# One GpSimd power per step for two norms, and a later spread of the RMS factor

### What is the reference?

```python
x = x + gnn(layernorm(x), adj)        # first norm
x = x + moe(layernorm(x))             # second norm

def gnn(x, adj):
    agg = epsilon * x + einsum('bnm,bmd->bnd', adj, x)
    h = agg @ W1 + b1                                   # 128 -> 512
    h = silu(h * rsqrt(mean(h * h) + 1e-6) * rms_weight)  # the RMS factor
    return h @ W2 + b2                                  # 512 -> 128

def moe(x):                           # 8 experts, best 2 of each token
    top_w, top_i = top_k(x @ Wg + bg, 2)
    w = softmax(top_w)
    return sum_e w[e] * (gelu(x @ W1[e] + b1[e]) @ W2[e] + b2[e])

def layernorm(x):
    return (x - mean(x)) / sqrt(var(x) + 1e-5)
```

### What does the change do?

A mean square of group s+1 and a variance of group s-1 are put side by side in one buffer, and GpSimd raises both (128x8) in one instruction at the start of its step s, where the second norm's power stood; the power of the RMS factor by itself is kept for group 0 alone. The first norm's powers of the groups whose statistics fall in one step become one instruction too. ScalarE copies the second norm's result into the payload, and the dispatches wait for it. On TensorE the spread moves behind the first of four parts of the second layer, the quadratic form behind the third, and the sum of squares behind the aggregation; the sum of squares now waits for the ranks of group g-3 to be used (one group later than before), and the prefix for one mean square fewer. VectorE's list is reordered to match.

```diff
@@ -117,12 +117,14 @@
         mv1 = sb("mv1", [P, G * JT, 2])
         var1 = sb("var1", [P, G * JT])
         rstd1 = sb("rstd1", [P, G * JT])
-        var2 = sb("var2", [P, G * JT])
+
+        powers_in = sb("powers_in", [P, G + 1, 2, JT])
+        powers = sb("powers", [P, G + 1, 2, JT])
         xn = sb("xn", [P, 3, JT, P])
         agg = sb("agg", [P, 3, GROUP])
         prod = sb("prod", [P, GROUP])
-        mean_sq = sb("mean_sq", [P, G * JT])
-        rrms = sb("rrms", [P, G * JT])
+        mean_sq0 = sb("mean_sq0", [P, JT])
+        rrms0 = sb("rrms0", [P, JT])
         agg_r = sb("agg_r", [P, 2, GROUP])
         hidden = sb("hidden", [P, C, GROUP])
         payload = sb("payload", [P, G * JT, PAY])
@@ -250,6 +253,12 @@
         def cols(g):
             return slice(g * JT, (g + 1) * JT)
 
+        def mean_sq_of(g):
+            return powers_in[:, g - 1, 0, :] if g else mean_sq0[:]
+
+        def rrms_of(g, j):
+            return powers[:, g - 1, 0, j:j + 1] if g else rrms0[:, j:j + 1]
+
         def expert_of(engine, i):
             if i < EARLY:
                 place = early_expert[i:i + 1, 0:1]
@@ -365,20 +374,27 @@
             pool.affine_select(out=before[:], in_=before[:], compare_op=ALU.is_ge, fill=1.0,
                                base=0, pattern=[[-1, P]], channel_multiplier=1).then_inc(pool_consts, 1)
 
-            def pow_ln1(g):
-                pool.wait_ge(var1_ready, g + 1)
-                pool.tensor_tensor(rstd1[:, cols(g)], var1[:, cols(g)], neg_half[:],
-                                   ALU.pow).then_inc(rstd1_ready, 1)
-
-            def pow_ln2(g):
-                pool.wait_ge(var2_ready, g + 1)
-                pool.tensor_tensor(payload[:, cols(g), RSTD], var2[:, cols(g)], neg_half[:],
-                                   ALU.pow).then_inc(rstd2_ready, 1)
-
-            def pow_rms(g):
-                pool.wait_ge(ms_ready, g + 1)
-                pool.tensor_tensor(rrms[:, cols(g)], mean_sq[:, cols(g)], neg_half[:],
-                                   ALU.pow).then_inc(rrms_ready, 1)
+            def pow_ln1(groups):
+                first, last = groups[0], groups[-1]
+                pool.wait_ge(var1_ready, last + 1)
+                many = slice(first * JT, (last + 1) * JT)
+                pool.tensor_tensor(rstd1[:, many], var1[:, many], neg_half[:, 0:len(groups) * JT],
+                                   ALU.pow).then_inc(rstd1_ready, len(groups))
+
+            def pow_rms0():
+                pool.wait_ge(ms_ready, 1)
+                pool.tensor_tensor(rrms0[:], mean_sq0[:], neg_half[:, 0:JT], ALU.pow).then_inc(rrms_ready, 1)
+
+            def pow_step(s):
+
+                first, last = (0 if live(s + 1) else 1), (2 if live(s - 1) else 1)
+                if live(s + 1):
+                    pool.wait_ge(ms_ready, s + 2)
+                if live(s - 1):
+                    pool.wait_ge(var2_ready, s)
+                pool.tensor_tensor(powers[:, s, first:last, :], powers_in[:, s, first:last, :],
+                                   neg_half[:, 0:(last - first) * JT].rearrange("p (a j) -> p a j", j=JT),
+                                   ALU.pow).then_inc(powers_ready, 1)
 
             def dispatch(g, j, k):
                 if k == 1:
@@ -386,6 +402,7 @@
                 else:
                     signal = early_dispatched if g < EARLY_GROUPS else late_dispatched
                 pool.wait_ge(rows_ready, g + 1)
+                pool.wait_ge(rstd_stored, g + 1)
                 pool.indirect_dma_start(
                     rows[k], bass.IndirectOffsetOnAxis(row_idx[:, g, j * TOP_K + k:j * TOP_K + k + 1], 0),
                     payload[:, g * JT + j, 0:WID], None).then_inc(signal, 16)
@@ -408,18 +425,18 @@
                     pool.memset(pad_rows[:, TOKEN:TOKEN + 1].bitcast(I32), T)
                     pool.iota(payload[:, :, TOKEN].bitcast(I32), [[P, G * JT]], base=0,
                               channel_multiplier=1).then_inc(pool_consts, 1)
-                if live(s - 1):
-                    pow_ln2(s - 1)
+                if 0 <= s <= G:
+                    pow_step(s)
                 if live(s - 2):
                     dispatch(s - 2, 0, 0)
                     dispatch(s - 2, 1, 0)
                 if live(s - 3):
                     dispatch(s - 3, 0, 1)
                     dispatch(s - 3, 1, 1)
-                for g in STATS_AT.get(s, ()):
-                    pow_ln1(g)
-                if live(s + 2):
-                    pow_rms(s + 2)
+                if s in STATS_AT:
+                    pow_ln1(STATS_AT[s])
+                if s == -2:
+                    pow_rms0()
                 if live(s - 2):
                     dispatch(s - 2, 2, 0)
                     dispatch(s - 2, 3, 0)
@@ -489,17 +506,19 @@
 
             def sum_squares(g):
                 pe.wait_ge(prod_ready, g + 1)
-                after(pe, prefix_used, g - 3)
+                after(pe, prefix_used, g - 2)
                 for j in range(JT):
                     mm = pe.matmul(bank(SM_BANK, MS + j, 1), prod[:, j * P:(j + 1) * P], ones[:, 0:1],
                                    start=True, stop=True)
                 mm.then_inc(ms_done, 1)
 
             def spread(g):
-                pe.wait_ge(rrms_ready, g + 1)
+                if g == 0:
+                    pe.wait_ge(rrms_ready, 1)
+                else:
+                    pe.wait_ge(powers_ready, g)
                 for j in range(JT):
-                    mm = pe.transpose(bank(QR_BANK, j * P, P),
-                                      rrms[:, g * JT + j:g * JT + j + 1].to_broadcast([P, P]), ident[:])
+                    mm = pe.transpose(bank(QR_BANK, j * P, P), rrms_of(g, j).to_broadcast([P, P]), ident[:])
                 mm.then_inc(spread_done, 1)
 
             def first_layer(s, chunks):
@@ -527,7 +546,7 @@
 
             def prefix(g):
                 pe.wait_ge(chosen_ready, g + 1)
-                pe.wait_ge(ms_ready, min(g + 4, G))
+                pe.wait_ge(ms_ready, min(g + 3, G))
                 ch = chosen[:, g % 2, :]
                 W = JT * KE
                 pe.matmul(bank(SM_BANK, PR, W), before[:], ch, start=True, stop=False)
@@ -555,11 +574,7 @@
                 first_layer(s, (0, 1))
                 if s == 0:
                     quadratic(1)
-                elif live(s + 1):
-                    spread(s + 1)
                 first_layer(s, (2, 3))
-                if s > 0 and live(s + 2):
-                    quadratic(s + 2)
                 if s == 0:
                     pe.wait_ge(setup_dve, 9)
                 pe.wait_ge(xt_loaded[s], 16)
@@ -567,19 +582,23 @@
                 residual(s, 0)
                 residual(s, 1)
                 second_layer(s, 0)
+                if s > 0 and live(s + 1):
+                    spread(s + 1)
                 second_layer(s, 1)
                 if s == 0:
                     sum_squares(1)
-                elif live(s + 2):
-                    sum_squares(s + 2)
                 residual(s, 2)
                 second_layer(s, 2)
+                if s > 0 and live(s + 2):
+                    quadratic(s + 2)
                 residual(s, 3)
                 second_layer(s, 3).then_inc(l2_done, 1)
                 if live(s - 1):
                     prefix(s - 1)
                 if live(s + 3):
                     aggregate(s + 3)
+                if s > 0 and live(s + 2):
+                    sum_squares(s + 2)
                 if s == 0:
 
                     spread(1)
@@ -659,6 +678,8 @@
 
             def tanh(g):
                 act.wait_ge(gap_ready, g + 1)
+                act.wait_ge(powers_ready, g + 2)
+                act.copy(payload[:, cols(g), RSTD], powers[:, g + 1, 1, :]).then_inc(rstd_stored, 1)
                 act.activation(half_tanh[:, cols(g)], gap[:, cols(g)], ACT.Tanh, scale=0.5).then_inc(tanh_ready, 1)
 
             def copy_agg(g):
@@ -753,7 +774,7 @@
 
             def mean_square(g):
                 dve.wait_ge(ms_done, g + 1)
-                dve.tensor_scalar(mean_sq[:, cols(g)], ps[:, SM_BANK, MS:MS + JT], RMS_EPS, RMS_EPS,
+                dve.tensor_scalar(mean_sq_of(g), ps[:, SM_BANK, MS:MS + JT], RMS_EPS, RMS_EPS,
                                   ALU.add, ALU.max).then_inc(ms_ready, 1)
 
             def scale_agg(g):
@@ -778,14 +799,14 @@
                 for j in range(JT):
                     m = dve.bn_aggr(payload[:, g * JT + j, MEAN:RSTD + 1], stats2[:, j, :])
                 ln2.link(m)
-                dve.tensor_scalar(var2[:, cols(g)], mine[:, :, RSTD], LN_EPS, None,
+                dve.tensor_scalar(powers_in[:, g + 1, 1, :], mine[:, :, RSTD], LN_EPS, None,
                                   ALU.add).then_inc(var2_ready, 1)
 
             def gate_scores(g):
-                dve.wait_ge(rstd2_ready, g + 1)
-                mine = payload[:, cols(g), :]
-                gate.link(dve.tensor_tensor(scaled[:], mine[:, :, X2 + P:PAY],
```

(28 more changed lines are left out.)

### Where does the old version spend its time?

The page is one execution under the profiler, slowest core; times in us unless marked ns, Lnnn a source line. Parts: engine busy times, 40 slices in busy tenths (PEclk is TensorE's granted clock), DMA queues, the critical chain, the costliest instruction groups (busy, mean ns, idle before and its releaser), DMA issues. The chain is left out here.

```text
span 532.5 us, 14004 instructions
## 1 busy us (share of the span) xinstructions
PE 479.1 (90%) x3693; PEld 424.1 (80%) x3693; DVE 356.1 (67%) x1486; ACT 262.2 (49%) x812; POOL 362.8 (68%) x334
## 2 busy tenths in 40 slices
PE   3697899999999998958869999999999999999993
PEld 2573667777777776747868899999999999999992
DVE  5747887666666666557746566666677676777762
ACT  1122233222222332334645677777777777777771
POOL 2423368888888887786777445555558888888886
PEclk9978999999999999979999999999999999999997
DMA  7991112222222221322234333222215555555541
GB/s 246 371 283 34 30 52 72 72 76 77 63 67 66 74 63 44 78 67 74 64 92 110 88 96 93 71 68 65 74 35 70 70 68 76 71 73 74 64 38 11
DMA packets 54576, 45.01 MB, mean 85 GB/s; under 512 B 9521, under 2 KB 46039, under 8 KB 54502
## 3 DMA queue, kind: packets, MB, share of 16 engines
q1 hardware_dynamic: 36480, 26.11, 18.3%
q0 software_dynamic: 16592, 17.13, 16.8%
q10 hardware_dynamic: 1430, 0.88, 0.5%
HBM read 25.75 MB, written 19.25 MB: 85 GB/s over the span
## 5 line engine op out<-in xcount | busy, mean ns | idle before, releaser
L697 ACT ACTIVATE gelu_t<-ps,block_w 128x128 f32<-128x128 f32 x568 | 162.7, 369 | 48.0 <-PE ps L599 48.0
L599 PE MATMUL ps<-slot_t,block_w 128*128 128x128 f32 x1136 | 153.3, 278 | 11.2 <-ACT slot_t L691 7.5
L389 POOL DMA_INDIRECT dispatched_rows<-payload,row_idx x128 | 127.3, 995 | 37.5 <-issue 34.1
L599 PEld LDWEIGHTS ps<-slot_t,block_w 128*128 128x128 f32 x1136 | 139.7, 194 | 14.9 <-ACT slot_t L691 9.3
L614 PE MATMUL ps<-experts,gelu_t 128*128 x1136 | 150.9, 276 | 0.3 <-ACT gelu_t L697 0.3
L614 PEld LDWEIGHTS ps<-experts,gelu_t 128*128 128x128 f32 x1136 | 138.6, 192 | 0.8 <-issue 0.7
L401 POOL DMA_INDIRECT out_y<-y_out,slot_rows x71 | 112.5, 1584 | 24.6 <-issue 24.6
L398 POOL DMA_INDIRECT out_y<-y_out,slot_rows x71 | 70.9, 998 | 54.7 <-DVE y_out L984 47.9
L977 DVE TENSOR_TENSOR y_bias<-ps,block_w 128x128 f32<-128x128 f32 x142 | 41.4, 292 | 71.4 <-PE ps L614 69.7
L965 DVE COPY block_w<-experts 128x644 f32 x142 | 72.7, 512 | 1.3 <-issue 1.2
L971 DVE TENSOR_SCALAR slot_n<-slot_rows 128x128 f32<-128x128 f32 x142 | 57.9, 410 | 15.5 <-DMA slot_rows<-dispatched_rows 15.3
(11 more groups left out here) (135 smaller groups left out, 453.7 us busy)
## 6 DMA issues: line engine op xcount, KB each, us to landing
slot_rows<-dispatched_rows SPq DMA_DIRECT2D x142, 66.5 KB, 2.0
xs<-in_x SPq DMA_DIRECT2D x16, 256.0 KB, 8.3
xs_t<-in_x_t SPq DMA_DIRECT2D x16, 256.0 KB, 3.1
experts<-in_f_w SPq DMA_DIRECT2D x16, 256.0 KB, 5.0
out_y<-y_out,slot_rows POOLq DMA_INDIRECT x142, 3.0
adj_in<-in_adj_t SPq DMA_DIRECT2D x16, 128.0 KB, 5.0
dispatched_rows<-payload,row_idx POOLq DMA_INDIRECT x128, 2.4
dispatched_rows<-pad_rows SPq DMA_DIRECT2D x18, 66.5 KB
```

The costliest lines, as they stand in the source:

```text
L389: pool.indirect_dma_start(rows[k], bass.IndirectOffsetOnAxis(row_idx[:, g, j * TOP_K + k:j * TOP_K + k + 1], 0), payload[:, g * JT + j, 0: ...
L599: mm = pe.matmul(bank((2 * i + c // 2) % FH_BANKS, c % 2 * SLOTS, SLOTS), block_w[:, i % BLOCKS, c * P:(c + 1) * P], slot_t[:, i % 2, :], ...
L697: act.activation(gelu_t[:, i % 2, c, :], ps[:, (2 * i + c // 2) % FH_BANKS, c % 2 * SLOTS:(c % 2 + 1) * SLOTS], ACT.Gelu, bias=block_w[:, ...
```

### What were the times without the change?

| | |
|---|---|
| median of 3 runs | 535.9 us (533.65 to 536.33) |
| profiled execution, its own time | 534.29 us |
| its span | 532.5 us |
| busy: PE, PEld | 479.1 us (90%), 424.1 us (80%) |
| busy: DVE, ACT | 356.1 us (67%), 262.2 us (49%) |
| busy: POOL | 362.8 us (68%) |
| granted TensorE clock, mean | 0.979 |
| PE busy from 75 to 135 us, from 135 to 200 us | 58.25 of 60 us, 62.74 of 65 us |
| POOL busy in the same stretches | 48.96 us, 53.15 us |

### What was predicted before the run?

GpSimd, at about 12.3 us per step, was taken to cap the graph stage, with TensorE close behind. Sum: 535.9 - 1.5 (GpSimd's saving and the aggregate) + 1 (ranks, later product) - 0.9 (mean square) = about 534.5 us, range 527.5 to 539.5.

### Did it help?

The edit cost 0.77% of the run time.

| | before | after |
|---|---|---|
| median of 22 runs each, taken side by side | 533.6 us | 538.2 us |
| ratio after / before | | 1.0077, 95% interval 1.0056 to 1.0097 |
| profiled execution, its own time (span) | 534.29 us (532.5 us) | 534.14 us (532.3 us) |
| busy: PE, DVE, POOL | 479.1, 356.1, 362.8 us | 482.0, 347.8, 352.5 us |
| granted TensorE clock, mean of the span | 0.979 | 0.961 |

The change is slower by 0.8%. The profiled execution of after is one of its quickest (the 22 runs go from 534.5 to 541.9 us, leaving out a disturbed one of 827.6 us at a mean granted clock of 0.56), so its trace shows how the time is rearranged, but not all of the loss. The spread goes with the clock: in the five quickest of its undisturbed executions (534.1 to 535.3 us) the granted clock is 0.968 in the mean, in the five slowest (539.4 to 541.9 us) 0.955.

What follows compares the result with a forecast made beforehand.

Steps and rivals of the forecast that it cites:

- The sums of squares now need the previous ranks: On VectorE the ranks stand behind the statistics of steps 1 to 3, and the product is later; charged 1 us.
- A power of 128x8 costs about 2.0 us: GpSimd, graph stage: one 128x8 power replaces two of 128x4 (1047 ns each), saving 0.1 us per step, 1.2 in 12.
- The waits for the mean square go: TensorE, graph stage: 1.9 us of waits for the mean square, of which half, 0.9 us, was counted as gain.
- The wait for the scaled aggregate is hidden: TensorE, 6.3 us of waits: new orders hide up to 0.4 us per step, capped by GpSimd; 1.5 us with its saving.
- ScalarE's copy is hidden: The copy on ScalarE was taken as hidden, with no time charged for it.
- the expert stage passes on what is saved: Expert stage, 300 us: the same work, begun earlier by what is saved before it.
- The strongest way to a slower result: VectorE, waiting in order for long power, later spread and quadratic form, loses 0.3 us in 13 steps: 539 us; slower 0.25.

### Why was the prediction wrong?

The prediction gave 534.5 us, 1.4 us under the 535.9 us known then, with a range to 539.5 us; 538.2 us came out, 4.6 us (0.8%) above the 533.6 us measured beside it. **The main cause: in steps 1 and 2 the changed kernel lets TensorE idle 3.05 and 1.65 us for the ranks (which number the tokens of each expert); on VectorE they stand behind the first norm's statistics, and TensorE's granted clock was at half behind the longer wait in all five traces that have it.** Moving only the statistics of steps 2 and 3 to where VectorE was idle anyway brought the changed kernel from a ratio of 1.0077 to 0.9951, about 6.7 us. Laying the statistics out one group a step gained about 5 us in the changed kernel and 0.1 us in the kernel before.

- *"The sums of squares now need the previous ranks, which stand behind the statistics of steps 1 to 3; I charge 1 us."* This is the step that failed. The mechanism was named, its size was not: in the profiled execution, one of the quickest, steps 1 to 4 took 59.2 us in place of 54.2, of which 0.8 us were lost in step 1, 3.1 in step 2 and 1.2 in step 4. In a slower one, of the changed kernel with single powers for the first norm, they took 63.4 us. Three things were missing. A wait of TensorE can cost more than its length: behind the 3.05 us the next first layer took 5.7 to 6.3 us in place of 3.7 in all five traces that have this wait, and behind the 1.65 us it took 6.5 us in one trace and 3.7 us in three. The waits feed one another: the slow first layer delays the spread, VectorE waits 3.93 us for it, and its statistics and ranks of that step are late in turn. And the late statistics hold up GpSimd, so that TensorE waited 1.53 us for a power in step 4. The Trainium skill, "TensorE: Matmul & The Clock Gate", section "Part 1: The HAM clock gate", says that the gate has just two levels, 1.2 and 2.4 GHz, and that how many slow matmuls a kernel gets varies from run to run, as its counting is not tied to the kernel's start. These traces agree: read by the microsecond, the granted clock of the changed kernel is 0.50 from 62 to 67 us and 1.00 from 68 us on, and of four kernels that differ only in how GpSimd's powers are made, one shows the 1.65 us of wait with a slow stretch behind it and three without.
- *A power of 128x8 costs about 2.0 us, so GpSimd saves 0.1 us a step and caps the pace at 12.3 us.* Too high: it took 1.70 us. A line through 4, 8 and 12 columns (1.04, 1.70, 2.29 us) has some 0.4 us fixed and 0.16 us per column; the price of a memset, 104 ns, had been taken for the fixed part. The step went from about 12.3 to 11.8 us, and steps 5 to 13 took 94.5 us in place of 98.3: 3.8 us gained where 1.5 had been counted. That GpSimd caps the pace was right: with the power split in two again the step became 12.16 us.
- *The waits for the mean square go, worth 0.9 us.* They went, but the wait for the ranks took their place, 5.6 us from 60 to 226 us against 1.9.
- *The wait for the scaled aggregate is hidden.* It went, 6.3 us of it from 60 to 226 us before and none after, but 3.6 us of waits for the power, ahead of the spread, stand in its place.
- *ScalarE's copy is hidden and the expert stage passes on what is saved.* The traces agree: of the dispatches one waited for the copy, 0.3 us, and from the first expert transpose to the end the traces of all eight kernels that were run took 296.7 to 298.3 us, whether the stage began at 233 or 241 us.
- *The strongest way to a slower result, VectorE falling 0.3 us behind in each of 13 steps, 539 us.* The time came near, the way did not: the full steps 5 to 12 ran 0.47 us faster each, and the loss was in steps 1 to 4.

The change had a second part on GpSimd, the first norm's powers merged and ahead of six dispatches, and it let GpSimd idle 8.7 us in step 2. With these powers behind the dispatches, steps 1 to 4 were 2.0 us shorter in the trace, but the ratio stayed at 1.0080 (1.0050 to 1.0110): not the main cause, and worth 2 us at most or so. With single powers the ratio was 1.0036 (1.0005 to 1.0068), about 2.2 us less than the changed kernel's with overlapping intervals, so whether they gain anything stays open.

Not all of the time is accounted for. The changed kernel's median lies 4.0 us above its profiled execution, and of the 6.7 us that the moved statistics gained, the traces show 2.9 us in steps 1 to 4. A second slow stretch, which cost 3.4 us in the one trace that has it, would fill most of either, but it was seen in one of the four traces that have the wait of 1.65 us, and how often it occurs was not counted. That it makes up the rest is argued, not shown.

### What carries over to other kernels?

Price a new dependency in the steps in which the engine that serves it has extra work, not in the steady step: the steady step gained 0.5 us here, and the first four steps lost more than all of it. Where an engine must wait in its list, put the work that nobody waits for into that wait, ahead of it. And charge a long wait of TensorE with the slow matmuls that may follow it: take their price from rows of such stretches (some 3 us each here), and look at several executions, since one may show the stretch and the next not.

### What did the runs show of the hardware?

GpSimd's power of a 128-row tile has a large part that grows with the columns (1.04, 1.70 and 2.29 us for 4, 8 and 12), so merging two of four columns saves 0.36 us and not a whole instruction of 1.04 us. The granted clock fell to 0.5 in stretches of some 6 to 7 us behind the waits of 3.05 us in all five traces that have one, and behind the waits of 1.65 us in one of four; each stretch cost about 3 us. Waits of 1.87 and 1.63 us in step 1 of the kernel before were followed by no slow layer. The first layer of step 1 was slow, wholly or in part, in all eight traces (6.55 us in the changed kernel) behind waits of 0.87 and 0.78 us; whether these waits are the reason was not tested. The times of the changed kernel spread over 7 us (534.5 to 541.9, 21 runs), while with the wait of 1.65 us gone they spread over 4 us (529.5 to 533.2, 12 runs).
